# The second chunk's first dense pair ahead of the first chunk's down, with its x and B loaded sooner

**Trace summary.** One profiled execution on the slowest core, in us unless ns is written; L12 is line 12 of the kernel. 1 busy time (PEld: TensorE's weight loads), 2 busy tenths in 40 slices (PEclk: granted clock), 3 DMA queues, 4 the chain that ended last, 5 costly groups with the idle time before them and its releaser, 6 DMA issues.

```text
span 1038.8 us, 25491 instructions
## 1 busy us (share of the span) xinstructions
PE 1019.9 (98%) x9899; PEld 710.8 (68%) x9899; DVE 607.8 (59%) x1356; ACT 367.2 (35%) x486; POOL 143.6 (14%) x104
## 2 busy tenths in 40 slices
PE   9799999999999999999999999999999999999997
PEld 7567776758677585766858667586775857668443
DVE  6664557672836638375483745738366383753486
ACT  5517454522415133241431514224151332412274
POOL 1412010201101011110101102011010111101050
PEclk9999999999999999999999999999999999999999
DMA  9979769455434444543346334454444445430333
GB/s 311 326 261 288 200 191 259 121 139 156 131 105 146 107 128 129 140 145 95 105 129 166 127 87 123 137 152 129 109 148 108 120 129 146 147 89 22 77 73 102
DMA packets 139405, 150.81 MB, mean 145 GB/s; under 512 B 72641, under 2 KB 112322, under 8 KB 137442
## 3 DMA queue, kind: packets, MB, share of 16 engines
q1 hardware_dynamic: 126482, 126.27, 44.5%
q10 hardware_dynamic: 12880, 23.96, 7.3%
HBM read 86.31 MB, written 8.39 MB: 91 GB/s over the span
## 4 chain that ended last, share of the span: by engine, by line
PE 87%; DVE 4%; SPq 4%; DMA 2%; issue 1%; ACT 1%; POOL 0%; ACTq 0%; DVEq 0%
PE ps_o L636 10%; PE ps_o L637 10%; PE ps_o L638 10%; PE ps_u L874 6%; PE ps_g L636 5%; PE ps_u L636 5%; PE ps_u L637 5%; PE ps_u L638 5%; PE ps_g L637 5%; PE ps_g L638 5%; PE ps_g L719 4%; PE ps_u L721 4%; PE ps_g L857 2%; SPq L461 1%; PE ps_o L719 1%
## 5 line engine op out<-in xcount | busy, mean ns | idle before, releaser
L1634 POOL TENSOR_TENSOR act_area<-gact,act_area 128x512 f16<-128x512 f32 x96 | 124.2, 1294 | 834.6 <-DVE act_area L1352 834.6
L1349 DVE SCALAR_TENSOR_TENSOR gact<-ps_u,gact 128x512 f32<-128x512 f32 x64 | 43.8, 685 | 182.8 <-ACT gact L1057 182.8
L636 PE MATMUL ps_g<-x_hi,wg_hi 128*128 128x256 f16 x504 | 137.7, 273 | 0.5 <-DVE gact L1349 0.5
L636 PE MATMUL ps_u<-x_hi,wu_hi 128*128 128x256 f16 x504 | 138.0, 274 | 0.0
L636 PE MATMUL ps_o<-wd_both,act_area 128*128 128x512 f16 (+1 forms) x352 | 134.2, 381 | 3.9 <-DVE wd_both L1245 3.0
L637 PE MATMUL ps_u<-x_lo,wu_hi 128*128 128x256 f16 x504 | 137.9, 274 | 0.0
L638 PE MATMUL ps_u<-x_hi,wu_lo 128*128 128x256 f16 x504 | 137.8, 273 | 0.0
L638 PE MATMUL ps_g<-x_hi,wg_lo 128*128 128x256 f16 x504 | 137.7, 273 | 0.0
L637 PE MATMUL ps_g<-x_lo,wg_hi 128*128 128x256 f16 x504 | 137.7, 273 | 0.0
L637 PE MATMUL ps_o<-wd_both,act_area 128*128 128x512 f16 (+1 forms) x352 | 134.0, 381 | 0.0
L638 PE MATMUL ps_o<-wd_both,act_area 128*128 128x512 f16 (+1 forms) x352 | 133.9, 380 | 0.0
(11 more groups left out here) (243 smaller groups left out, 2113.7 us busy)
## 6 DMA issues: line engine op xcount, KB each, us to landing
b_raw<-in_b_all SPq DMA_DIRECT2D x120, 204.0 KB, 3.9
b_gu<-b_hi SPq DMA_DIRECT2D x30, 688.0 KB, 5.7
qhT_area<-in_a_d_all SPq DMA_DIRECT2D x128, 88.0 KB, 2.0
b_gu<-b_lo SPq DMA_DIRECT2D x15, 688.0 KB, 8.0
x_stage<-in_xc SPq DMA_DIRECT2D x15, 512.0 KB, 3.6
xres<-in_x SPq DMA_DIRECT2D x28, 256.0 KB, 2.8
out<-xres SPq DMA_DIRECT2D x28, 256.0 KB, 2.4
x_stage<-in_a_gu_all SPq DMA_DIRECT2D x104, 64.0 KB, 2.7
```

Source lines behind the costliest of these rows:

```text
L636: pe.matmul(psum_out, l_hi, r_hi, start=first, stop=False)
L1349: v.scalar_tensor_tensor(out=a, in0=banks[bank][1][0:M, 0:n * CH], scalar=gate_unscale * ACT_SCALE, in1=a, op0=ALU.mult, op1=ALU.mult).the ...
L1634: nc.gpsimd.tensor_tensor(act_lo[0:M, 2 * p:2 * p + n].rearrange("p a n -> p (a n)"), gact[0:M, p % 2, 0:n].rearrange("p a n -> p (a n)"), ...
```

**Starting point.**

- median of 3 runs: 1043.49 us (1043.02 to 1043.78)
- the profiled execution: 1040.66 us, span 1038.8 us
- mean granted TensorE clock: 0.996
- busy: TensorE 1019.9 us (98%), VectorE 607.8 us, ScalarE 367.2 us, GpSimd 143.6 us

**Task.**

```python
# first layer; e = expert of the batch entry, F = 1376, rank 16
gate = x @ W_gate.T + 0.5 * (x @ A_gate[e].T) @ B_gate[e].T
up   = x @ W_up.T   + 0.5 * (x @ A_up[e].T)   @ B_up[e].T
act  = silu(gate) * up
y    = act @ W_down.T + 0.5 * (act @ A_down[e].T) @ B_down[e].T
# second layer; aq: 8 bit by row, wq: ternary by the mean of |w|
h    = relu(aq(y) @ wq(w_gate).T) ** 2 * (aq(y) @ wq(w_up).T)
out  = x + aq(h) @ wq(w_down).T
```

**Modification.**

- TensorE: the LoRA products of pairs 3 and 4 of the first chunk move ahead of the dense pair 5. The second chunk's dense pair 0 moves from behind the first chunk's down to ahead of it, with the order of products that takes x's high half first. The LoRA of down moves behind both halves of the second chunk's dense pair 1.
- SyncE: the second x is issued ahead of down's weights; the slots of down's B and the second B are issued ahead of A of down.
- VectorE: the second x is split after the fifth activation pair, as soon as the first chunk's dense products are done, not after all its work on down's weights and A of down. The low half of B is made ahead of those of A, in this and in the next chunk; the first chunk's step on t of down goes behind that on t of gate and up.
- ScalarE: pieces 8 and 9 of the weights are issued later, the first part of B is converted before piece 8. The second B is converted ahead of A, and the first loads of the second layer's weights wait for its low half.

```diff
--- before.py
+++ after.py
@@ -229,6 +229,7 @@
         s_bhi = sem("b_hi_made")
         s_blo = sem("b_lo_made")
 
+        s_dense = sem("first_dense_done")
         s_gu = sem("gate_up_done")
         s_f = sem("ffn_gate_up_done")
         s_a = sem("lora_a_done")
@@ -520,17 +521,17 @@
             spread_b_gu(HI_LANES, b_hi, s_bgu, B_RANGES[0][1], B_GU)
             sp.wait_ge(s_blo, 2)
             spread_b_gu(LO_LANES, b_lo, s_bgu, B_RANGES[0][1], B_GU)
+            sp.wait_ge(s_xlo, 1)
+            load_x(1)
             for n in range(NGU, NP):
                 first_piece(n)
+            spread_b_d((0, 2), b_hi)
+            spread_b_d((1,), b_lo)
+            gather_b(later)
             gather_a_d(expert)
             expert = later
-            sp.wait_ge(s_xlo, 1)
-            load_x(1)
             sp.wait_ge(s_agu_lo, 1)
             gather_a_gu(expert, a_gu_first)
-            spread_b_d((0, 2), b_hi)
-            spread_b_d((1,), b_lo)
-            gather_b(expert)
             sp.wait_ge(s_gu, PAIRS)
             sp.wait_ge(s_bhi, 3)
             spread_b_gu(HI_LANES, b_hi)
@@ -674,8 +675,9 @@
                     pe.wait_ge(s_free, piece_for("gu"[c], m))
                 w_hi, w_lo = [gu_tile((wg, wu)[c][h], m) for h in range(2)]
                 for k in range(KH):
-                    split_products(banks[bank][c][:, half:half + CH], w_hi[k], w_lo[k],
-                                   x_hi[:, k, :], x_lo[:, k, :], k == 0 and (lora or m % 2 == 0), False)
+                    mm = split_products(banks[bank][c][:, half:half + CH], w_hi[k], w_lo[k],
+                                        x_hi[:, k, :], x_lo[:, k, :], k == 0 and (lora or m % 2 == 0), False)
+                return mm
 
             def lora_tile(m, c, bank, last):
                 half = (m % 2) * CH
@@ -692,7 +694,8 @@
             def dense_pair(p, bank, first=False):
                 for m in tiles(p):
                     for c in range(G2):
-                        dense_tile(m, c, bank, False, first)
+                        mm = dense_tile(m, c, bank, False, first)
+                return mm
 
             def dense_half(p, bank, half):
                 for c in range(G2):
@@ -728,16 +731,16 @@
                 else:
                     pe.wait_ge(s_h, FSTEPS * (i - 1 - KEPT) + n + 1)
 
-            def first_tile(bank):
+            def first_tile(i, bank):
 
                 w = [[gu_tile((wg, wu)[c][h], 0) for h in range(2)] for c in range(G2)]
                 to = [banks[bank][c][:, 0:CH] for c in range(G2)]
-                pe.wait_ge(s_xhi, 1)
+                pe.wait_ge(s_xhi, i + 1)
                 for c in range(G2):
                     pe.wait_ge(s_whi, piece_for("gu"[c], 0))
                     for k in range(KH):
                         pe.matmul(to[c], w[c][0][k], x_hi[:, k, :], start=(k == 0), stop=False)
-                pe.wait_ge(s_xlo, 1)
+                pe.wait_ge(s_xlo, i + 1)
                 for c in range(G2):
                     for k in range(KH):
                         pe.matmul(to[c], w[c][0][k], x_lo[:, k, :], start=False, stop=False)
@@ -755,7 +758,7 @@
 
             def first_gate_up():
                 at = [bank for _, _, bank in FIRST_STEPS]
-                first_tile(at[0])
+                first_tile(0, at[0])
                 for c in range(G2):
                     dense_tile(1, c, at[0], False, first=True)
                 dense_pair(1, at[1], first=True)
@@ -770,11 +773,17 @@
                     lora_pair(n, at[n])
                 pe.wait_ge(s_act, 1)
                 dense_pair(4, at[4], first=True)
+                pe.wait_ge(s_bgu, 16 * SLOT)
+                lora_pair(3, at[3])
+                lora_pair(4, at[4])
                 pe.wait_ge(s_act, 2)
-                dense_pair(5, at[5], first=True)
-                pe.wait_ge(s_bgu, 16 * SLOT)
-                for n in range(3, PAIRS):
-                    lora_pair(n, at[n])
+                dense_pair(5, at[5], first=True).then_inc(s_dense, 1)
+                lora_pair(5, at[5])
+
+                pe.wait_ge(s_act, 5)
+                first_tile(1, 0)
+                for c in range(G2):
+                    dense_tile(1, c, 0, False)
 
             def lone_gate_up(i):
 
@@ -893,11 +902,10 @@
                     down(i, 1)
                     lora_a_down(i, ps_t, beside)
                     lora_a(i + 1)
-                    dense_pair(0, 0)
-                    down_lora(i)
                     dense_half(1, 1, 0)
                     turn_t_gu(i + 1)
                     dense_half(1, 1, 1)
+                    down_lora(i)
                     return
                 lora_a_down(i, ps_g[0], beside)
                 if beside:
@@ -1092,9 +1100,11 @@
                         weight_hi(NGU + DOWN_BESIDE.index(n))
                 for m in range(NGU + len(DOWN_BESIDE), NP):
                     weight_hi(m)
+                b_hi_next(1)
                 a_d_hi(0, first=True)
                 a_gu_hi(1)
-                b_hi_next(1)
+
+                act.wait_ge(s_blo, 3)
                 for at in range(ABS_FIRST):
                     load_piece(1, SECOND[at])
 
@@ -1170,13 +1180,13 @@
             act.dma_start(id16[:, :], ident16).then_inc(s_const, 16)
             act.dma_start(mask[:, :, :, :].rearrange("p b c r -> p (b c r)"), own_mask).then_inc(s_const, 16)
             act.dma_start(mask_d[:, :], own_mask_d).then_inc(s_const, 16)
+            weight_hi(6)
             load_piece(0, 8)
+            weight_hi(7)
             load_piece(0, 9)
-            weight_hi(6)
-            weight_hi(7)
             a_gu_hi(0)
+            b_hi_first(0)
             weight_hi(8)
-            b_hi_first(0)
             weight_hi(9)
             for n in range(10, NGU):
                 load_piece(0, n)
@@ -1260,9 +1270,11 @@
                 dve.wait_ge(s_bhi, made)
                 lo_half(b_lo[:, c0:c1], b_raw[:, c0:c1], B_SCALE, b_hi[:, c0:c1]).then_inc(s_blo, 1)
 
-            def split_x(i, first=False):
+            def split_x(i):
                 dve.wait_ge(s_x, 16 * (i + 1))
-                if not first:
+                if isinstance(i, int) and i == 1:
+                    dve.wait_ge(s_dense, 1)
+                elif not isinstance(i, int) or i > 1:
                     dve.wait_ge(s_gu, PAIRS * i)
                 v.tensor_scalar(x_hi[:, :, :], x_stage[:, :, :], X_SCALE, None, ALU.mult).then_inc(s_xhi, 1)
                 dve.wait_ge(s_xhi, i + 1)
@@ -1418,15 +1430,16 @@
                     act_pair(0, n, bank)
                     if n in DOWN_BESIDE:
                         weight_lo(NGU + DOWN_BESIDE.index(n))
+                    if n == PAIRS - 2:
+                        split_x(1)
                 for m in range(NGU + len(DOWN_BESIDE), NP):
                     weight_lo(m)
+                b_lo_part(3, 0, B_ALL)
                 a_d_lo(0)
-                split_x(1)
                 a_gu_lo(1)
-                b_lo_part(3, 0, B_ALL)
-                t_d_lanes(0, ps_t)
                 t_gu_rows(1, 0)
                 t_gu_rows(1, 1)
+                t_d_lanes(0, ps_t)
                 tst_gu_copy(1)
 
             def second_body():
@@ -1441,10 +1454,10 @@
                     if n == 3:
                         a_gu_lo(2)
                 split_x(2)
+                b_lo_part(4, 0, B_ALL)
                 t_d_lanes(1)
                 t_gu_rows(2, 0)
                 t_gu_rows(2, 1)
-                b_lo_part(4, 0, B_ALL)
                 tst_gu_copy(2)
 
             def third_body():
@@ -1523,15 +1536,15 @@
                 if not last:
                     q_store(i, 1)
 
-            split_x(0, first=True)
+            split_x(0)
             for n in range(8):
                 weight_lo(n)
             a_gu_lo(0)
             dve.wait_ge(s_const, 48)
             t_gu_rows(0, 0)
             t_gu_rows(0, 1)
+            b_lo_part(1, *B_RANGES[0])
             weight_lo(8)
-            b_lo_part(1, *B_RANGES[0])
             tst_gu_copy(0)
             weight_lo(9)
             b_lo_part(2, *B_RANGES[1])
```

**Predicted.** TensorE, busy 98% of the span, was taken as the bound. Of 4.5 us to win, 2.5 return as a stall and the rounding wait leaves 0.2; with 0.6 from B's spread, 0.8 us sooner: 1042.7 us, range 1040.3 to 1045.2.

**After the run.** New time over old: 0.9981, so close to no change.

The changed kernel takes 1040.84 us (median of 17 runs, 1038.54 to 1042.69); the kernel before 1043.49 us (17 runs, 1040.79 to 1044.72). The ratio is 0.9981, 95% interval 0.9973 to 0.9989: about 2.0 us less.

A forecast was written before the change was run, and what follows sets the result against it.

The forecast's parts named there:

- the stall on down's weights: First chunk, down's third step: TensorE's 3.0 us wait for weights not yet split, which the change aims to remove.
- two new stalls: TensorE waits 2.5 us for the second x's split, then for scales and rounding before the second chunk's third pair.
- B's first spread: First chunk: of TensorE's 2.4 us wait, 0.6 us is won; its issue at 23.53 us stays behind SyncE's own queue.
- The wait for the second x: Ahead of the second chunk's dense pair: x_hi ready at about 45.8 us, a new stall giving back 2.5 of 4.5 us.
- its way to the slower side: Clock falls at the new gap before the second chunk's pair, late weights lengthen dense pairs: 3 us together, 1046.0 us; slower 0.15.
- The rounding wait behind the LoRA of down: Second chunk's third pair waits 3.4 us for scales and rounding, 1.0 us covered; starts about 77.5 us, 0.2 us sooner.
- the fall behind the old stall: Behind the stall on down's weights, matmuls take 0.63 instead of 0.38 us until about 52 us; 1.3 us to win.

**Why the forecast of 0.8 us less was close, and what it missed.**

The forecast said: the stall on down's weights goes, two new stalls take nearly all of it back, B's first spread gains a little; 0.8 us less in sum, 1042.7 us. Measured were 2.0 us less, 1040.84 us, ratio 0.9981 (0.9973 to 0.9989). That is within the range and just within 0.2%, but the sum left out the term that made the result. The result is a loss of about 1.8 us in the first chunk and up to the third pair of the second, where the forecast had 0.8 us of gain, and a gain of about 4 us that shows in the third chunk, where it had nothing. That the two errors of opposite sign left the time near the forecast is luck.

**The main cause, which the forecast left out.** The diff also moves, in the second chunk, VectorE's making of the low half of B (the second LoRA matrix) ahead of its steps on t of down and of gate and up. Here t is the product with A, the first LoRA matrix; ScalarE makes the high half of A and B, VectorE the low half. The forecast counted no term behind the second chunk's third pair. With this line alone moved in the kernel before, the kernel took 1038.68 us against 1043.08 us (ratio 0.9959, 0.9944 to 0.9974); with this line alone put back in the changed kernel it took 1045.30 us (1.0017, 1.0004 to 1.0030). The chain, as the traces show it: B's low half is made sooner, so SyncE issues its spread at 109.5 and not at 115.7 us; what stands behind it in SyncE's list no longer comes late, and A of the fourth chunk has landed when ScalarE comes to it. Before, ScalarE waited 3.37 us there, with two pieces of the second layer's weights and the fifth activation behind it in its order; fourth and fifth activation were 10.16 us apart, after 8.20 us. That the wait for A is what costs was shown by leaving B and SyncE as they were and taking A's split behind the two pieces of weights: 1039.49 us against 1043.79 us, ratio 0.9955 (0.9938 to 0.9972).

The Trainium skill, page "Perfetto Trace Analysis", section "Tensor Engine Instruction (MATMUL, LD_WEIGHTS)", says of ScalarE, VectorE and GpSimd that they are "strict FIFO". By that rule an instruction that waits for A holds all that follows it; this case's traces agree: ScalarE waited 3.37 us at A, and the fifth activation, which needs nothing of that A, came 1.96 us later behind the fourth than in the changed kernel.

TensorE was 98% busy all the same, and the wait isn't in its list under A. It shows there as waits of 0.9 us (for GpSimd's act_lo) and 1.6 us (for VectorE's rows of t), against one of 0.8 us after. From the last activation of the third chunk (152.04 us before, 154.81 us after) to TensorE's transposing of t (166.36 and 169.14 us) both kernels need 14.3 us: TensorE waits there for VectorE in both (1.60 and 0.75 us), so the 2 us arrive whole.

**The size of it.** The trace before has more than these 2 us in the stretch: from the fourth activation of the second chunk at 89.33 us to the first of the fifth chunk at 237.91 us it takes 148.6 us, in the changed kernel 145.0 us (94.06 to 239.02 us), with the line put back 147.1 us (94.82 to 241.89 us). In the three other traces in which the fifth activation wasn't held it takes 144.7 us (line moved alone), 145.0 us (A behind the weights) and 144.9 us (changed kernel, with the wait for the rounding filled). What follows, to the end of the span, takes 800.9 to 801.0 us in all six traces. So some 2.1 us are the wait for A and what follows from it. The other 1.5 us of before are a fall of the clock behind its wait of 1.6 us, which the execution with the line put back did not have, though it had the same wait:

```profile
166.00:168.00 2.00, 1.64 (x15) 1.06 (x16) 2.00 (x6) 1.04 (x1) 0.00 (x0) 0.98 0.96 308
168.00:170.00 2.00, 2.00 (x11) 1.40 (x10) 1.90 (x8) 1.54 (x3) 0.00 (x0) 0.50 1.06 329
170.00:172.00 2.00, 2.00 (x15) 1.55 (x13) 0.93 (x6) 1.55 (x4) 0.00 (x0) 0.67 0.99 240
```

The columns end with the granted clock, DMA share and GB/s; 0.50 is 1.2 of 2.4 GHz. The timed 4.3 us (2.7 to 5.8 us by the interval) is more than the 2.1 us. Such falls, if they are more frequent with the longer wait, account for a part only: the mean granted clock of the timed executions is 0.9966 for the 18 of before and 0.9973 for the 7 with the line moved alone, and 0.0007 of 1040 us is 0.7 us. Of the executions with a mean clock of 0.998, the six of before took 1041.8 us on average and the five with the line moved 1038.2 us, still 3.6 us apart. What the rest is stays open.

**The stall on down's weights goes: right.** It was 3.0 us and isn't in the list after; down began at 54.55 us with its weights split.

**The wait for the second x: right in kind, too small.** Forecast was x_hi at 45.8 us and a stall of 2.5 us. x_hi ended at 47.95 us and the stall was 2.8 us; in the profile with the line put back the stall was 2.8 us too. Splitting x_hi took 1.64 us where 1.15 us was taken from before, and the LoRA products ahead of it ended 1.6 us later than forecast (45.2 us against 43.6 us), in part since the granted clock had fallen between 33 and 37 us, behind the wait for B's spread. That fall isn't the change's: the kernel with nothing but the line in the second chunk moved shows it too (granted clock 0.86 and 0.80 from 30 to 40 us), the profiled execution of before doesn't. What the forecast's sum left at nothing is the clock behind this new stall. It fell there too: to 0.50 from 48 to 50 us and 0.83 from 50 to 52 us in the changed kernel, to 0.50 and 0.65 with the rounding wait filled, but not in the profile with the line put back. The forecast had named this only as its way to the slower side.

**B's first spread sooner by 0.6 us: wrong.** The wait for it was 2.8, 3.4 and 2.0 us in three profiles of the new first chunk, 2.4, 2.7 and 1.4 us in three of the old one. ScalarE did convert B sooner (19.93 against 20.94 us), but SyncE issued the spread at 23.66 us against 23.53 us, as the forecast's own reason had it. The waits of one first chunk scatter by more than 1 us from trace to trace; a gain isn't seen in them, and a loss isn't shown either.

**The rounding wait behind the LoRA of down: right, and its second part missed.** Forecast were the LoRA of down 3.4 us ahead of the second chunk's third pair, and only 1.0 us of matmuls to cover that. (The 0.2 us that the forecast still counted as won at this pair are a slip: it took 73.5 us for the end of the dense halves, where its own terms, 76.3 - 0.56 - 2.0, give 73.7 us.) In the trace the chain of scales starts at 77.36 us, the pair at 80.78 us, 3.4 us later, with a wait of 2.20 us; before it was 0.23 us. But behind this wait the granted clock fell to 0.50, which cost another 1.4 us in the trace: with the wait filled with 18 matmuls that compute nothing needed the fall was gone and the activations of the second and fourth pair stood 5.96 us and not 7.40 us apart. The kernel took 1040.14 us then (0.9970 of before, 0.9957 to 0.9982, against 0.9981, 0.9973 to 0.9989, of the change); since the intervals overlap, the times don't show this gain. The forecast took the fall behind the old stall into its account as a gain of 1.3 us, and none behind the new stalls.

**The sum of the first chunk.** Old: 3.0 + 0.2 + 0.5 us of waits and 1.3 us of low clock, 5.0 us. New: 2.8 + 2.2 us of waits and 1.4 us of low clock, 6.4 us, and about 0.5 us more of wait for B's spread (the means of the three, less than their scatter). That makes 1.9 us more; timed are 1.8 us (1.0017, so 0.4 to 3.1 us) with the line in the second chunk put back. The agreement proves little, as this sum leaves out the fall of the clock behind the new stall of 2.8 us. By the traces alone it is more: from the first activation of the first chunk to the fourth of the second it takes 56.2, 56.6 and 56.2 us with the old first chunk (before, line moved alone, A behind the weights), and 60.4 and 59.1 us with the new one (changed kernel, line put back), 2.6 to 4.2 us more. What is shown is that the first chunk became slower, by new stalls and low clock behind them; the exact size isn't.

**What to carry to other kernels.**

Go through every hunk of a diff that reorders work, also those that look like tidying far from the place that the change is named after: ask of each which in-order list it unblocks, and follow that list to its last entry, as the gain here came from a DMA queue that was some 3 us late, 30 us further on. Here the list of waits of the busiest engine didn't name the cause; the distances between the same events on the helper engines did. When a stall replaces a stall, count a low clock as possible behind the new one as well as behind the old one: here it cost about 1.4 us where it came, and it didn't always come.

**What was not expected of the hardware.**

The granted clock fell to 0.50 behind TensorE's waits of 2.2 us in both profiles that have the rounding wait unfilled, and stayed at 1.00 where the wait was 0.2 us. Behind the 2.8 us wait for the second x it fell in two of three profiles. Elsewhere it wasn't the wait's length alone: behind waits of 1.6 us in the third chunk it fell in one execution (168 to 172 us, before) and not in another (the changed kernel with the line put back), and behind the 2.4 us wait for B's spread it stayed at 1.00 in the profile of before, while it fell behind 2.8 us in the changed kernel's, and behind 2.0 us in the one with the rounding wait filled. The Trainium skill, page "TensorE: Matmul & The Clock Gate", section "Part 1: The HAM clock gate", gives 1.2 GHz for the gated and 2.4 GHz for the busy state; the matmuls of 512 columns agree, with starts 0.43 us apart at the low and 0.22 us at the high level. These falls go with part of the scatter between executions of one kernel: of 18 executions of before, the three with a mean clock of 0.995 took 1044.9 us on average, the six with 0.998 took 1041.8 us. One trace of each kernel can thus point the wrong way: the two profiled executions here show the changed kernel 1.2 us slower.
